# Level products of a triangular inverse: two 64x64 corners in turn in place of one 128x128 product

## The edit

At levels 0 to 4 each product of x and of y becomes two products, of the upper left and of the lower right 64x64 corner; the loop over the corners is inside the loop over the four matrices, so that the corners alternate. The off-diagonal corners of `wide` and `right` are no longer written. The gate that the last level had now stands before x and y of every level. Nothing else changes: ScalarE's and VectorE's instructions are the same.

```diff
+        corners = (slice(0, HP), slice(HP, P))
...
             def level_x(f, m, i):
                 pe.wait_ge(f.s["T0"], LV * m + i + 1)
-                if i == LV - 1:
-                    pe.sem_inc(s["pe_gate"], 1)
+                pe.sem_inc(s["pe_gate"], 1)
                 for u in range(U):
                     if i < LV - 1:
-                        mm = pe.matmul(f.wide[:, u, :], f.At[:, u, :], f.T[:, u, :], start=True, stop=True)
+                        for d in corners:
+                            mm = pe.matmul(f.wide[d, u, d], f.At[d, u, d], f.T[d, u, d], start=True, stop=True)
...
                 pe.wait_ge(f.s["X"], LV * m + i + 1)
-                if i == LV - 1:
-                    pe.sem_inc(s["pe_gate"], 1)
+                pe.sem_inc(s["pe_gate"], 1)
                 for u in range(U):
                     if i < LV - 1:
-                        mm = pe.matmul(f.right[:, u, :], f.X[:, u, :], f.Tt[:, u, :], start=True, stop=True)
+                        for d in corners:
+                            mm = pe.matmul(f.right[d, u, d], f.X[d, u, d], f.Tt[d, u, d], start=True, stop=True)
```

## The program it belongs to

```python
def step(S, xs):
    qt, kt, vt, gt, bt = xs
    S = S * jnp.exp(gt)[..., None, None]
    kv = jnp.einsum('bhk,bhkv->bhv', kt, S)
    delta = (vt - kv) * bt[..., None]
    S = S + jnp.einsum('bhk,bhv->bhkv', kt, delta)
    o = jnp.einsum('bhk,bhkv->bhv', qt * scale, S)
    return (S, o)
```

## Where the time went without the edit

| | us |
|---|---|
| Median of 3 runs | 3911.65 |
| Lowest and highest run | 3900.7, 3918.11 |
| Span of the profiled execution | 3912.5 |
| TensorE (PE) busy in it | 3615.0 (92%) |
| VectorE (DVE) busy | 2131.4 (54%) |
| ScalarE (ACT) busy | 1672.4 (43%) |
| GpSimd (POOL) busy | 827.5 (21%) |

### One profiled run, no edit

How to read it: one execution, slowest core, us unless ns; L and a number is a source line. 1 busy time by engine, 2 the same in 40 slices (tenths; PEclk the granted TensorE clock), 3 DMA queues, 4 the chain that set the end, 5 groups by cost and what they waited for, 6 DMA issues and landing times. The chain is left out here.

```text
span 3912.5 us, 56006 instructions
## 1 busy us (share of the span) xinstructions
PE 3615.0 (92%) x19318; PEld 2817.6 (72%) x19318; DVE 2131.4 (54%) x4279; ACT 1672.4 (43%) x3964; POOL 827.5 (21%) x569
## 2 busy tenths in 40 slices
PE   5996999996899999999999999999999996899998
PEld 2444787884677878778778787787787875787787
DVE  6673555554555555555555555555555553455454
ACT  3343223221455455554554555545555453323221
POOL 1123002000423223223232232232222211201200
PEclk8998999998999999999999999999999998899999
DMA  4003102103000000000000000000000001211110
GB/s 157 11 32 119 43 32 97 65 22 105 11 1 7 17 2 7 17 2 7 18 1 7 18 1 6 18 6 2 18 7 6 12 12 55 76 64 65 65 54 33
DMA packets 61152, 126.88 MB, mean 32 GB/s; under 512 B 3008, under 2 KB 8384, under 8 KB 59840
## 3 DMA queue, kind: packets, MB, share of 16 engines
q1 hardware_dynamic: 60864, 123.26, 9.0%
HBM read 98.09 MB, written 25.17 MB: 32 GB/s over the span
## 5 line engine op out<-in xcount | busy, mean ns | idle before, releaser
L1607 DVE COPY_PREDICATED b_Tt<-b_new_part,banks 128x256 f32<-128x256 uint8 x320 | 157.6, 493 | 557.8 <-PE banks L1858 557.8
L895 PE MATMUL banks<-f_x_hi,f_w_hi 128*128 128x512 f32 x1024 | 408.4, 399 | 43.1 <-ACT f_silu L764 23.7
L895 PE MATMUL banks<-f_x_lo,f_w_hi 128*128 128x512 f32 x1024 | 406.0, 397 | 0.0
L895 PE MATMUL banks<-f_x_hi,f_w_lo 128*128 128x512 f32 x1024 | 405.8, 396 | 0.0
L1526 DVE SCALAR_TENSOR_TENSOR b_conv<-b_raw,b_taps,b_conv 128x512 f32<-128x512 f32 x384 | 376.2, 999 | 2.9 <-ACT b_conv L1279 2.6
L1339 ACT COPY b_em<-banks 128x256 f32<-128x256 f32 x320 | 120.5, 376 | 545.0 <-PE banks L1844 545.0
L1858 PEld LDWEIGHTS banks<-b_Tt,b_em 128*128 128x128 f32 x2560 | 331.5, 192 | 23.9 <-issue 9.6
L1844 PE MATMUL banks<-b_T,b_At 128*128 128x128 f32 x2560 | 347.5, 279 | 0.5 <-ACT b_T L1330 0.5
L1858 PE MATMUL banks<-b_Tt,b_em 128*128 128x128 f32 x2560 | 341.4, 276 | 0.9 <-ACT b_em L1339 0.6
L830 DVE TENSOR_TENSOR f_h<-banks,f_silu 128x512 f32<-128x512 f32 x128 | 87.1, 689 | 435.6 <-PE banks L895 358.8
L1844 PEld LDWEIGHTS banks<-b_T,b_At 128*128 128x128 f32 x2560 | 313.4, 193 | 14.7 <-ACT b_T L1330 7.0
(11 more groups left out here) (264 smaller groups left out, 7229.2 us busy)
## 6 DMA issues: line engine op xcount, KB each, us to landing
f_x_tok<-rows SPq DMA_DIRECT2D x16, 1024.0 KB, 7.5
f_stage<-in_ffn_gate SPq DMA_DIRECT2D x8, 1024.0 KB, 6.8
f_stage<-in_ffn_up SPq DMA_DIRECT2D x8, 1024.0 KB, 8.5
f_stage<-in_ffn_down SPq DMA_DIRECT2D x8, 1024.0 KB, 4.9
f_x_res<-rows SPq DMA_DIRECT2D x8, 1024.0 KB, 5.6
f_part<-f_x_res SPq DMA_DIRECT2D x8, 1024.0 KB, 4.3
f_x_res<-f_part SPq DMA_DIRECT2D x8, 1024.0 KB, 5.6
b_w_load<-in_b_qkvz SPq DMA_DIRECT2D x8, 1024.0 KB, 6.1
```

Source lines behind the costliest of these rows:

```text
L895: mm = pe.matmul(bank, w[:, b, kind, cols], x[:, k, :], start=(k == 0 and i == 0), stop=(k == KD - 1 and i == 2))
L1607: dve.copy_predicated(half(f.Tt, i + 1, 1), new_part[:, i, :].rearrange("p (a n) -> p a n", n=LEVELS[i + 1]), half(f.right, i + 1, 1)).the ...
```

## Forecast, written ahead of the run

TensorE was taken to bound the kernel, the chain through VectorE's copy close behind. Halves saving 1.9 us and outside stays 0.8 gave 2.7 us per pair, 86 us: 3911.65 - 86 = 3826 us, range 3775 to 4050.

## Timing with the edit

Run time went down by 2.8%.

The median fell from 3910.73 to **3799.44 us** (4 runs each); the ratio is 0.9717, with a 95% interval of 0.9699 to 0.9736. That is 111 us less, where 86 were forecast. The profiled execution spans 3803.5 us, against 3912.5 before. Lines of the changed kernel are one higher than before (L1858 is now L1859).

A forecast was written before the change was run, and what follows sets the result against it.

The forecast's parts named there:

- Two corners in turn, 0.47 us a step: x and y steps, levels 0 to 4: disjoint corners overlap, 8 x 0.058 us, saving 0.42 per step.
- The rival that they queue: All 640 steps: both corners' records queue as one corner's do, 0.93 us per step; 4011 us, chance 0.28.
- break-even of 0.047 per record: Pitch per record in x and y from which queueing makes the kernel slower: about 0.047 us upward.
- The change of shape, 0.33 us: TensorE going to 64x64 and back: 0.14 us in, 0.19 out, 11 new stays per pair, 3.6 us.
- the front's surplus: Stretch from transpose A,0 to transpose A,2 in each pair: 0.68 us less was forecast.
- 0.09 and 0.20: Savings in us per pair charged for x(A,0) and y(A,0), two stays outside the halves.
- The chain as the next bound: Between y and the transpose: VectorE's copy to Tt becomes the next lateness; a half takes 2.87 us.
- The gates at nothing: 20 semaphore increments per pair before x and y: costed at nothing; all bare, 2 us per pair, 64 us.
- the six halves at 0.21 us each: Half levels (turn back, z, y, x) from transpose A,2 on: each falls from 3.08 to 2.87 us.
- the path of 0.93 us from y: From y's last record through VectorE's write of Tt to the same flight's transpose: 0.93 us, 1.25 while GpSimd runs.
- The floor per record: Rival in x and y steps: each record costs 0.064 us whatever its size, a step 1.02; 4069 us, chance 0.05.
- the price at each change of corner: Rival: 7 corner changes of 0.05 us per step, 224 us on top of queueing; 4240 us, chance 0.03 with clock.

The follow-up runs named there:

- one corner left out: The changed kernel without the upper left corner's products at levels 0 to 4, against the kernel before: 3800.86 us, ratio 0.9730.
- corner by corner: The changed kernel with all four products of the upper corner sent before all four of the lower, against the kernel before: 3918.51 us, ratio 1.0023.
- quarters: Four 32x32 products in turn at levels 0 to 3, on the changed kernel with z's second half behind x: 3703.0 us, ratio 0.9480 to the kernel before.

## Looking back

### Why the prediction was right, and where its size was off

**Two corners in turn, 0.47 us a step: right.** The row had 0.058 for one corner; the disjoint cells were the argument for half of it, and no row could decide. Measured 0.52 from y to x, with the first record's 0.05 that the sum has in the change of shape, and the second corner free (one corner left out: no change). The argument was not the whole of it: the prediction said nothing of the order on which the overlap hangs. The rival that they queue holds in part as soon as eight records of a corner stand in a row (corner by corner, +0.2%). Its break-even of 0.047 per record fits: there 16 records take 0.74 + 0.06, 0.050 each, and the time came back to that of before. The Trainium skill (TensorEngine Tiling (Array Packing), Tiling Modes) says that tiles operate independently; the trace agrees for corners in turn, 16 records in the 0.68 us of eight. By the Trainium skill (TensorE: Matmul & The Clock Gate, Part 3, The mechanism) products start in strict program order; the trace contradicts that, as the last section shows.

**The change of shape, 0.33 us: right within some hundredths,** in the rows of the changed kernel (0.09 before the first record, as before) and in halves that differ by one stay (medians 2.87 and 2.58, 0.29 apart). Beside float32r products it is less than was charged: a part of the first record's excess was there before, for the change of type. This shows in the front's surplus of 0.29 us: y(A,0) starts 1.51 us after x(A,0) (1926.19 to 1927.70 in the changed kernel), 0.15 sooner than before, and the next transpose 1.73 after that y, 0.43 sooner, where 0.09 and 0.20 stood in the sum.

**The chain as the next bound: right,** and the halves were met: five of 2.87 and one of 3.19 make 17.54 us, measured 17.31 (2.89 each). Moving 0.43 us of z between y and the transpose gave 61 us more.

**The gates at nothing: right,** within 0.2% on the kernel before.

**What failed is a term of the sum: the six halves at 0.21 us each.** I set 2.87 against 3.08, a half of before without a wait, though the same text gave a mean of 3.22 for six of them (3.20 over all pairs). The measured saving is 3.20 - 2.89 = 0.31. Six times 0.10 is 0.6 of the 0.7 us per pair that were missed. A saving is the difference of two means, and the waits of the old halves belong in it.

Over half of these 0.6 us lies in one place, the second of the six halves: it fell from 3.37 to 2.83 us, 0.54 where 0.21 was charged. It had been counted as a clean half, but its wait isn't the path of 0.93 us from y. VectorE has two convolutions between its copies there, while GpSimd runs, and starts the copy only when they are done. Order of time on DVE, before and after:

```profile
1979.54 3.27 DVE L1526 SCALAR_TENSOR_TENSOR b_conv<-b_raw,b_taps,b_conv 128x512 f32<-128x512 f32 x2
1982.73 0.41 DVE L1607 COPY_PREDICATED b_Tt<-b_new_part,banks 128x256 f32<-128x256 uint8 x1
...
1936.97 2.52 DVE L1527 SCALAR_TENSOR_TENSOR b_conv<-b_raw,b_taps,b_conv 128x512 f32<-128x512 f32 x2
1939.60 0.43 DVE L1608 COPY_PREDICATED b_Tt<-b_new_part,banks 128x256 f32<-128x256 uint8 x1
```

The same two convolutions last 3.27 us before and 2.52 after (3.18 and 2.47 on the mean of the pairs), so this half was bound by VectorE's own work before, and the gain came from a term that the sum doesn't have. Why they last less is open: GpSimd's L1147 (L1148 after) runs beside them in both kernels. The rest of the 0.6 is small differences of the other five halves (between 0.13 more and 0.04 less than 0.21 each); the first, with GpSimd running, was forecast to save 0.16 and saved 0.24.

The floor per record and the price at each change of corner fell: quarters at under 0.01 us per record show neither.

### What to carry to other kernels

Small float32 products on disjoint diagonal parts of the array cost no more than one of them if they stand in turns in the program; with eight records of one part in a row the gain was gone, as TensorE reached past only three that waited for the same part. Write the corners in the inner loop. Each stay in another tile shape cost about 0.3 us here, so put the small products of independent chains side by side and share it. When a step on the bounding engine gets shorter, ask what its length used to cover, and price the saving from the mean of the old round, waits included, not from its cleanest example, and look at what the other engine does in each of its places.

### What the hardware showed unexpectedly

TensorE starts products out of program order. In the changed kernel the last level's x (L1847) uses a free part of the array behind y of the other flight (L1859), and its records start among the other's last ones; order of time on PE:

```profile
1952.90 0.56 PE L1859 MATMUL banks<-b_Tt,b_em 64*64 64x64 f32 x12
1953.29 0.24 PE L1847 MATMUL banks<-b_T,b_At 64*64 64x64 f32 x1
1953.30 0.28 PE L1859 MATMUL banks<-b_Tt,b_em 64*64 64x64 f32 x4
1953.37 0.57 PE L1847 MATMUL banks<-b_T,b_At 64*64 64x64 f32 x7
```

Four records of y start after the first of x in this pair. In 29 of the 32 pairs it is six, three for each corner, which fits the three of corner by corner.

Start by start, the two corners' records come as pairs 0.007 us apart, one pair per 0.058; four quarters come 0.007 apart, one group of four per 0.032. A pair of corners costs what one of them costs (one corner left out); a quarter alone wasn't run. The starts of records on disjoint parts of the array can be 7 ns apart. The 0.064 of the 32-column transposes isn't a floor for every small record; what holds the transposes stays open.
